# Block 0 of a local-attention kernel weighs whole turned probability tiles: one masked VectorE copy becomes a plain ScalarE copy

## The chip, the cores and the metric

The kernel runs on one NeuronCore of a Trainium2 chip. Its metric is the device time of one execution in microseconds (us), as the median of several. The profile is that of one further execution. Engines are named as the profile names them: PE (TensorE) multiplies matrices into PSUM banks, PEld is its weight load, DVE (VectorE), ACT (ScalarE) and POOL (GpSimd) work on elements, SP only issues transfers (DMAs); ACT can issue transfers too.

## The reference

Input `x` is eight blocks of 512 tokens by 256 channels. What is computed, per block:

```
q, k, v = split(x @ Wqkv)                    # 16 heads of 16 channels, rotary turns on q and k
scores  = q @ k.T / 4, kept where 0 <= query - key <= 127
x1      = layernorm(x + (softmax(scores) @ v) @ Wout)
h       = silu(x1 @ w1.T * s1) * (x1 @ w2.T * s2)          # 1024 wide
h       = gelu(gelu(h @ h1.T * sh1) @ h2.T * sh2)
out     = layernorm(x1 + h @ w3.T * s3)
```

A query tile of 128 tokens therefore needs the keys of its own tile up to the diagonal, and the keys of the tile before it beyond the diagonal: together exactly 128 keys for each query.

## The kernel before, in words

The work is cut into 8 blocks, and the attention of a block into 16 steps: four groups of four heads, and in each group four query tiles (`g, i = divmod(T, 4)`). Step T is a loop index that all five engines share; each engine's program is an unrolled loop over T with its own order inside a step, and semaphores tie them together. Steps 0 to 23 are the ramp: only attention (and the first projections of block 1 and 2) runs, since the feed-forward part of block 0 needs block 0's attention, its output projection and its layer norm. From step `FFN_AT = 24` on, each step also has three pieces of feed-forward matmuls (L892), and from there the PE is given work without a break until the end.

In a step T of the attention, in order of the data:

- PE, `scores(T)` (L802): the scores of four heads into two banks, own tile and tile before side by side. It waits until step T-1's banks have been read (`merged`).
- ACT, `copy_scores(T)` (L1087), only for T not divisible by 4: copies the previous tile's half into `merged_s`. Then `exponentials(T-1)` (L1097): four exponentials with their sums.
- DVE, `merge(T)` (L1343 in the first tile of a group, which has no tile before it; L1348 elsewhere, a predicated copy over ACT's copy): writes one 128x128 tile per head whose entries are the own tile's score on and below the diagonal and the previous tile's score above it. Then the row minimum (L1352). Then `rotations(T)` (L1315 to L1321) in steps 7, 9, 13, 15 and 23, then `masks(T-3)`, then, in some steps, the rest of the list below.
- POOL, `normalise(T-2)` (L1716): multiplies by the inverse sums.
- PE, `prob_transpose(T-3)` (L814): turns the four tiles into the one bank `ps_probT`; it waits for `mask_done` of the tile before. `weigh_behind(T-4)` (L827): multiplies `probT` with v into `ps_head`.
- DVE, `masks(T-3)` (L1362, L1364): the turned tile holds own-tile keys in its lower part and previous-tile keys in its upper part. Two predicated copies put them apart: lower part into `probT[i][:, :, 0:128]`, upper part into `probT[i-1][:, :, 128:256]`. The other halves stay zero, since the tiles are zeroed once at the start and the masks never change.

Other work of the ramp in the same queues: ACT makes `ring_hi` (high parts of feed-forward weights, L1145) in steps 8, 13 and 18, `qk_hi` (L1080) in steps 10 and 16, `wo_hi` (L1283) in step 6 and `head_hi` (L1107) in steps 7, 11, 15, 19; all stand behind the exponentials in a step. POOL makes the matching low parts (`qk_lo` L1673, `ring_lo` L1689, `xT_lo` L1678). `load_xT(2)` (L496) brings block 2's input, issued by SP in step 14; `x_top(2)` on DVE (L1436) and `x_bottom(2)` on POOL split it in step 16. Step 23 ends with `bx_low` on DVE (L1413), which releases the first feed-forward piece. Dummy matmuls (`warm`, L899) fill PE in steps that have no projection: five of 128x512 each.

Of the kernel before, what the change touches and what calls it, by code (L numbers as in the profile page):

```python
# [47 lines left out]

LOAD_2, SPLIT_2 = 14, 16
QK_LOAD = (13 - 16, 13 - 16, 3, 4)  # L50
# [4 lines left out]

WARM_FIRST, WARM_STEP = 14, 5

# [107 lines left out]
def proj_block(T, step):  # L165


    if att_block(T + 1, step) == NB - 1:
        return NB - 1
    b = att_block(T, step)  # L170
    return b if b != NB - 1 else None


# [51 lines left out]
def build(nc, x, xT, wqkv, wout, wffn, wh2, w3, s1, s2, sh1, sh2, s3, cos, sin, lower, upper, bias, ident, out):  # L225
    x_v = x.rearrange("(b t p) d -> b p t d", b=NB, t=NT)
    out_v = out.rearrange("(b t p) d -> b p t d", b=NB, t=NT)
    with ExitStack() as ctx:
# [88 lines left out]
        half1_hi, half1_lo = sb("half1_hi", [P, 2, TB], F32R), sb("half1_lo", [P, 2, TB], F32R)  # L317
        half0 = sb("half0", [P, 2, TB])
        assert cursor[0] <= zone_h0_end

# [55 lines left out]
        qk_in = [sem(f"qk_in{i}") for i in range(NQK)]  # L376
        v_ready = sem("v_ready")
        score_done, copied, merged, low_ready = sem("score_done"), sem("copied"), sem("merged"), sem("low_ready")
        exp_done, probT_done, mask_done = sem("exp_done"), sem("probT_done"), sem("mask_done")
# [67 lines left out]
        def _(sp):  # L447
# [166 lines left out]
            for T in range(STEP_END):  # L614
                if T == LOAD_2:
                    load_xT(2)
                for hf in range(2):
# [91 lines left out]
        def _(pe):  # L709
# [96 lines left out]
            def prob_transpose(T):  # L806

                pe.wait_ge(prob_ready, T + 1)
                if T == 0:
                    pe.wait_ge(v_ready, 2)  # L810
                else:
                    pe.wait_ge(mask_done, T)
                for c in range(GH):
                    mm = pe.transpose(ps_probT[:, c * P:(c + 1) * P], prob[T % NPROB][:, c, :], ident_s[:, :])  # L814
                mm.then_inc(probT_done, 1)

            def weigh(b, hg, j):

                if j == 0:
# [3 lines left out]
                    else:  # L823
                        pe.wait_ge(head_read, NG * b + hg)
                n = 2 * P if j < NT - 1 else P
                for c in range(GH):
                    mm = pe.matmul(ps_head[32 * c:32 * c + 32, j * P:j * P + n],  # L827
                                   v_s[b % 2][:, j, hg * GH + c].rearrange("p d x -> p (d x)"),
                                   probT[j][:, c, 0:n], start=(j == 0), stop=(j == NT - 1),
                                   skip_group_check=True)  # L830
                mm.then_inc(head_done, 1)

            def weigh_behind(T):
# [7 lines left out]
                if tiles:  # L841
                    pe.wait_ge(mask_done, T + 1)
                for j in tiles:
                    weigh(b, s // NT, j)
# [76 lines left out]
            pe.wait_ge(const_in, 16 * N_CONST)  # L921
            pe.wait_ge(zero_set, 6)
            warm(ps_score[0], wq_hi[:, 0, 0:P], wq_hi[:, 1, 0:TB], WARM_FIRST)
            pe.wait_ge(rope_read, 4)

            def attention_step(T):
# [7 lines left out]
                if not uses or T == FFN_AT - 1:  # L934
                    warm(ps_ffn[2], wq_hi[:, 0, 0:P], wq_hi[:, 1, 0:TB], WARM_STEP)
                if T >= LAG_TURN:
# [130 lines left out]
        def _(act):  # L1067
# [23 lines left out]
            def exponentials(T):  # L1091
# [8 lines left out]
                a.then_inc(exp_done, 1)  # L1100

            def head_top(b, hg):

                g = NG * b + hg
                act.wait_ge(head_done, NT * (g + 1))
                wait_count(act, att_in[g % 2], 32 * (g // 2))
                act.activation(head_hi[g % 2][:, :], ps_head[:, :], ACT.Copy).then_inc(head_hi_ready, 1)  # L1107
# [14 lines left out]
            def h0_top(b, m):  # L1122

                act.wait_ge(gate_ready, KH * b + m + 1)
                if b == 0:
                    act.wait_ge(qk_out, QK_STORES)
                    for g in range(WHOLE):
                        act.wait_ge(qk_in[g], qk_count(g))
# [111 lines left out]
            for T in range(STEP_END):  # L1240
                f = (T - FFN_AT) % STEPS
                b = ffn_block(T, f)
                a = att_block(T, TURN_STEP[1] + 1)
                if a is not None and a > 0:
# [11 lines left out]
                if 1 <= T < STEPS * NB + 1:  # L1256
                    exponentials(T - 1)
                for m in HIGH_STEP.get(f, ()):
                    if b is not None:
# [50 lines left out]
        def _(dve):  # L1310
# [43 lines left out]
            def masks(T):  # L1354
# [7 lines left out]
                op = dve.copy_predicated(probT[i][:, :, 0:P], lower_s[:].unsqueeze(1).broadcast_to([P, GH, P]), turned)  # L1362
                if i > 0:
                    op = dve.copy_predicated(probT[i - 1][:, :, P:2 * P],  # L1364
# [133 lines left out]
            dve.wait_ge(const_set, 4)  # L1498
            dve.wait_ge(zero_set, 6)

            for T in range(STEP_END):
# [18 lines left out]
                if T < STEPS * NB:  # L1520
                    merge(T)
                if T < FFN_AT:
                    rotations(T)
# [9 lines left out]
                if a is not None:  # L1533
                    bx_low(a, 0)
                    if a == 0:
                        bx_low(a, 1)
                for hg in range(NG):
                    a = att_block(T, HEAD_STEP[hg])
# [119 lines left out]
        def _(pool):  # L1658
# [107 lines left out]
            for v in v_s:  # L1766
                pool.memset(v[:].rearrange("p t h d x -> p (t h d) x")[:, :, 1], 0.0).then_inc(zero_set, 1)
            qk_bottom(0, 1)
            for T in range(STEP_END):
                f = (T - FFN_AT) % STEPS  # L1770
                b = ffn_block(T, f)
                if LAG_NORM <= T < STEPS * NB + LAG_NORM:
                    normalise(T - LAG_NORM)
                for hf in range(2):
                    a = att_block(T, QK_B[hf] + 1)
# [106 lines left out]
```

## Time and profile before

| quantity | value |
|---|---|
| time, median of 3 runs | 1273.02 us (1270.95 to 1273.19) |
| the profiled execution | 1271.77 us, span 1270.0 us |
| PE busy | 1244.4 us, 98% of the span |
| DVE, ACT, POOL busy | 64%, 51%, 41% |
| first feed-forward matmul (L892) | 106.93 us after the start |

The span is the stretch from the first to the last instruction in the profile. A busy PE includes the dummy matmuls. In the rows below the first number is a start in us from the beginning of the span, the second a duration in us; "x2" merges two instructions of one kind that follow each other; what stands in brackets is the idle time of that engine just before, and what ended it.

### The profile page before, as it was taken

How to read it: one execution, taken by the hardware profiler on the slowest of the kernel's cores; microseconds unless marked ns; L12 is line 12 of the kernel's file. 1: busy time of each engine (PE TensorE's matmuls, PEld its weight loads, DVE VectorE, ACT ScalarE, POOL GpSimd, SP SyncE). 2: the span in 40 equal slices, each digit the busy share in tenths (PEclk: the TensorE clock that was granted, in tenths of full speed). 3: DMA queues.
4: the chain of work that ended last, by engine and by line, in shares of the span. 5: the costliest groups of instructions: out<-in, count | busy, mean ns of one | idle time of the engine just before them, and what ended most of it. 6: DMA issues, size and time to landing. Idle time of an engine off the chain costs nothing.

```text
span 1270.0 us, 21744 instructions
## 1 busy us (share of the span) xinstructions
PE 1244.4 (98%) x7250; PEld 1000.5 (79%) x7250; DVE 812.9 (64%) x1508; ACT 646.5 (51%) x1858; POOL 515.6 (41%) x540
## 2 busy tenths in 40 slices
PE   8989999999999999999999999999999999999997
PEld 6656778778778778778777777888888888888886
DVE  6988768756855865864864862329667457557544
ACT  4765655654653653644653651457465274274332
POOL 4565433532642542543453661429544015114201
PEclk9999999999999999999999999999999999999999
DMA  6783897987786787688589967887885664664521
GB/s 162 207 235 96 254 335 263 238 276 217 215 280 196 229 266 239 193 246 273 184 222 318 368 222 268 307 328 277 310 336 187 228 232 175 210 262 166 174 92 51
DMA packets 110383, 296.50 MB, mean 233 GB/s; under 512 B 13376, under 2 KB 22208, under 8 KB 110144
## 3 DMA queue, kind: packets, MB, share of 16 engines
q1 hardware_dynamic: 110176, 294.98, 71.7%
q8 instruction: 59, 0.97, 0.3%
q14 instruction: 52, 0.43, 0.1%
q10 hardware_dynamic: 96, 0.13, 0.1%
HBM read 205.93 MB, written 80.22 MB: 225 GB/s over the span
## 4 chain that ended last, share of the span: by engine, by line
PE 89%; DMA 4%; DVE 2%; SPq 2%; POOL 1%; issue 1%; ACT 0%; ACTq 0%; DVEq 0%; POOLq 0%
PE bank L892 39%; PE bank L1046 24%; PE bank L980 7%; PE bank L814 5%; PE bank L802 4%; PE bank L827 4%; PE bank L719 3%; PE bank L739 2%; PE bank L728 1%; DMA ring_raw<-in_wffn 1%; DMA xT_raw<-in_xT 1%; DMA ring_lo<-w_lo_d 0%; PE bank L782 0%; PE bank L1021 0%; DMA wq_f<-in_wqkv 0%
## 5 line engine op out<-in xcount | busy, mean ns | idle before, releaser
L1046 PE MATMUL bank<-op_hi,wc 128*128 128x512 f32 x880 | 281.3, 390 | 0.0
L1716 POOL TENSOR_TENSOR prob<-prob,inv 128x512 f32<-128x512 f32 x128 | 133.3, 1043 | 222.2 <-DVE inv L1372 222.1
L892 PE MATMUL bank<-h_hi,ring_hi 128*128 128x512 f32 x512 | 206.2, 403 | 1.5 <-DVE ring_lo L1441 1.1
L892 PE MATMUL bank<-h_hi,ring_lo 128*128 128x512 f32 x512 | 200.2, 391 | 0.0
L892 PE MATMUL bank<-h_lo,ring_hi 128*128 128x512 f32 x512 | 199.4, 389 | 0.0
L1097 ACT ACTIVATE prob<-merged_s,low 128x128 f32<-128x128 f32 x512 | 198.5, 399 | 0.0
L1046 PEld LDWEIGHTS bank<-op_hi,wc 128*128 128x128 f32 x880 | 165.5, 188 | 33.2
L1046 PE MATMUL bank<-op_lo,wc 128*128 128x512 f32 x440 | 171.9, 391 | 0.0
L1087 ACT ACTIVATE merged_s<-bank 128x256 f32<-128x256 f32 x192 | 63.1, 382 | 200.7 <-PE bank L802 200.7
L1450 DVE TENSOR_TENSOR op_lo<-r,op_hi 128x512 fp32r<-128x512 f32 x112 | 96.8, 868 | 48.6 <-ACT op_hi L1178 48.4
L1348 DVE COPY_PREDICATED merged_s<-take_s,bank 128x256 f32<-128x256 uint8 x192 | 73.9, 439 | 76.0 <-ACT merged_s L1087 75.7
L892 PEld LDWEIGHTS bank<-h_hi,ring_lo 128*128 128x128 f32 x512 | 96.1, 188 | 21.2
L892 PEld LDWEIGHTS bank<-h_hi,ring_hi 128*128 128x128 f32 x512 | 96.3, 188 | 20.2 <-DVE ring_lo L1441 1.6
L892 PEld LDWEIGHTS bank<-h_lo,ring_hi 128*128 128x128 f32 x512 | 96.5, 188 | 17.8
L1683 POOL TENSOR_TENSOR h_lo<-h_s,h_hi 128x512 fp32r<-128x512 f32 x64 | 82.3, 1297 | 67.8 <-ACT h_hi L1130 67.7
L1178 ACT ACTIVATE op_hi<-r 128x512 fp32r<-128x512 f32 x112 | 67.5, 619 | 80.1 <-PE bank L1046 77.1
L892 PE MATMUL bank<-bx_hi,ring_hi 128*128 128x512 f32 x256 | 104.5, 408 | 0.5 <-DVE bx_lo L1413 0.4
L1362 DVE COPY_PREDICATED probT<-lower_s,bank 128x512 f32<-128x512 uint8 x128 | 94.0, 734 | 14.5 <-PE bank L814 13.6
L1097 ACT ACTIVATION_READ_ACCUMULATOR prob<-merged_s,low 128x1 f32 x512 | 101.2, 198 | 0.0
L892 PE MATMUL bank<-bx_hi,ring_lo 128*128 128x512 f32 x256 | 100.8, 394 | 0.0
L892 PE MATMUL bank<-bx_lo,ring_hi 128*128 128x512 f32 x256 | 100.1, 391 | 0.0
L1699 POOL TENSOR_SCALAR vareps<-cmeanvar 128x2 f32<-128x2 f32 x16 | 5.7, 356 | 225.8 <-DVE cmeanvar L1399 225.7
(143 smaller groups left out, 2569.6 us busy)
## 6 DMA issues: line engine op xcount, KB each, us to landing
ring_hi<-w_hi_d SPq DMA_DIRECT2D x84, 512.0 KB, 5.7
ring_lo<-w_lo_d SPq DMA_DIRECT2D x84, 512.0 KB, 7.6
wc<-wc_d SPq DMA_DIRECT2D x84, 512.0 KB, 3.4
qk_s<-qk_d SPq DMA_DIRECT2D x120, 192.0 KB, 7.4
h_d<-h_s SPq DMA_DIRECT2D x64, 256.0 KB, 6.1
r<-h_d SPq DMA_DIRECT2D x64, 256.0 KB, 6.1
qk_d<-qk_hi SPq DMA_DIRECT2D x28, 512.0 KB, 6.4
wc_d<-wc SPq DMA_DIRECT2D x28, 512.0 KB, 5.0
```

Source lines behind the costliest of these rows:

```text
L814: mm = pe.transpose(ps_probT[:, c * P:(c + 1) * P], prob[T % NPROB][:, c, :], ident_s[:, :])
L892: mm = pe.matmul(acc[:, :], w, a, start=(first and n == 0), stop=(last and n == 2))
L980: mm = pe.matmul(ps_y[b % 2][t // 2][:, (t % 2) * D:(t % 2 + 1) * D], a, w, start=(u % KH == 0 and t % 2 == 0 and n == 0), stop=(u % KH == ...
L1046: mm = pe.matmul(ps_tile[m][:, :], wt, a, start=(o in OPENS and kk == 0 and n == 0), stop=(kk == QK - 1 and n == 2), skip_group_check=True)
L1087: act.activation(merged_s[T % 2][:, r::2, :], ps_score[r][:, :].rearrange("p (h n) -> p h n", h=2)[:, :, P:2 * P], ACT.Copy).then_inc(copi ...
L1097: a = act.activation(prob[T % NPROB][:, c, :], merged_s[T % 2][:, c, :], ACT.Exp, bias=low[T % 2][:, c:c + 1], scale=-1.0, accum_out=total ...
L1178: act.activation(op_hi[O % NOP][:, kk, :], source[o][:, kk, :], ACT.Copy).then_inc(op_high, 1)
L1348: dve.copy_predicated(dst, take_s[:].unsqueeze(1).broadcast_to([P, 2, P]), src).then_inc(merged, 1)
L1362: op = dve.copy_predicated(probT[i][:, :, 0:P], lower_s[:].unsqueeze(1).broadcast_to([P, GH, P]), turned)
L1450: dve.tensor_tensor(op_lo[O % NOP][:, kk, :], source[o][:, kk, :], op_hi[O % NOP][:, kk, :].bitcast(F32), ALU.subtract).then_inc(op_split, 1)
L1683: pool.tensor_tensor(h0_lo[:, m, :], h0_s[m % 2][:], h0_hi[:, m, :].bitcast(F32), ALU.subtract).then_inc(h0_split, 1)
L1716: pool.tensor_tensor(p[:], p[:], inv[T % 2][:].unsqueeze(2).broadcast_to([P, GH, P]), ALU.mult).then_inc(prob_ready, 1)
```

## The change

In block 0 alone (steps 0 to 15) the upper predicated copy on DVE goes. ACT instead copies the whole turned tile, lower and upper part, into `probT[i-1][:, :, 128:256]` (`plain`). PE weighs that whole tile with the values of tile i-1; what the lower part has thereby been given wrongly is put right by weighing the lower part not with v of tile i but with the difference `vdiff` = v of tile i less v of tile i-1, which POOL computes once in step 1. Around it:

- `plain(T)` waits for `mask_done` of T+1, which is DVE's remaining copy of the same tile; it stands in ACT's step T+3 between the exponentials and the rest. PE's next `prob_transpose` waits for `plain_done` as well, as do the weighings.
- the weighing of tiles 1 and 2 is two sets of four matmuls over 128 columns instead of one set over 256; tile 3 has one set as before.
- before block 1 uses the tiles, POOL zeroes the three right halves (steps 18 to 20), and DVE's first masks of block 1 wait for it (`upper_clear`).
- `load_xT(2)` moves from SP's step 14 to ACT's step 15.
- the dummy matmuls are two instead of five in steps 0 to 7.
- in step 23 DVE's rotations move from before `masks` to after `bx_low`.
- `vdiff` lies where the feed-forward operand h0 lies later, so the first use of h0 waits for the last weighing of block 0.

```diff
-LOAD_2, SPLIT_2 = 14, 16
+LOAD_2, SPLIT_2 = 15, 16
-WARM_FIRST, WARM_STEP = 14, 5
+WARM_FIRST, WARM_STEP, WARM_WHOLE = 14, 5, 2
+def plain_count(T):
+    T = min(T, STEPS - 1)
+    return T - T // NT
@@ sync
-                if T == LOAD_2:
-                    load_xT(2)
@@ tensor: prob_transpose, weigh, weigh_behind
                     pe.wait_ge(mask_done, T)
+                    if T <= STEPS:
+                        wait_count(pe, plain_done, plain_count(T - 1))
+                if b == 0 and j > 0:
+                    pe.wait_ge(vdiff_ready, 1)
+                    for c in range(GH):
+                        mm = pe.matmul(ps_head[32 * c:32 * c + 32, j * P:(j + 1) * P],
+                                       vdiff[:, j - 1, hg * GH + c].rearrange("p d x -> p (d x)"),
+                                       probT[j][:, c, 0:P], start=False, stop=(j == NT - 1), skip_group_check=True)
+                    if j < NT - 1:
+                        for c in range(GH):
+                            mm = pe.matmul(ps_head[32 * c:32 * c + 32, (j + 1) * P:(j + 2) * P],
+                                           v_s[0][:, j, hg * GH + c].rearrange("p d x -> p (d x)"),
+                                           probT[j][:, c, P:2 * P], start=False, stop=False, skip_group_check=True)
+                    mm.then_inc(head_done, 1)
+                    return
@@ scalar
+            def plain(T):
+                g, i = divmod(T, NT)
+                act.wait_ge(mask_done, T + 1)
+                wait_count(act, head_done, NT * (g - 1) + i)
+                act.activation(probT[i - 1][:, :, P:2 * P], ps_probT[:, :].rearrange("p (c n) -> p c n", c=GH),
+                               ACT.Copy).then_inc(plain_done, 1)
+                if T == LOAD_2:
+                    act.wait_ge(misc_done, MISC_NO["B", 1, 1] + 1)
+                    act.dma_start(xT_raw[:], xT[2]).then_inc(xT_in, 16)
...
                     exponentials(T - 1)
+                if LAG_TURN <= T < STEPS + LAG_TURN and (T - LAG_TURN) % NT:
+                    plain(T - LAG_TURN)
@@ vector: masks, the loop
-                if i > 0:
+                if i > 0 and b > 0:
+                    if b == 1 and s < NT:
+                        dve.wait_ge(upper_clear, i)
                     op = dve.copy_predicated(probT[i - 1][:, :, P:2 * P],
                                              upper_s[:].unsqueeze(1).broadcast_to([P, GH, P]), turned)
-                if T < FFN_AT:
+                if T < FFN_AT - 1:
                     rotations(T)
...
+                if T == FFN_AT - 1:
+                    rotations(T)
@@ gpsimd
+                if T == 1:
+                    pool.wait_ge(v_ready, 2)
+                    v = v_s[0][:].rearrange("p t h d x -> p t (h d) x")[:, :, :, 0]
+                    pool.tensor_tensor(vdiff[:].rearrange("p t h d x -> p t (h d) x")[:, :, :, 0], v[:, 1:NT], v[:, 0:NT - 1],
+                                       ALU.subtract).then_inc(vdiff_ready, 1)
+                if T in (18, 19, 20):
+                    j = T - 18
+                    pool.wait_ge(head_done, STEPS - NT + j + 1)
+                    pool.memset(probT[j][:, :, P:2 * P], 0.0).then_inc(upper_clear, 1)
```

## Rows read from the trace of the kernel before

**Rows 1.** Busy time by engine in one stretch of the feed-forward part: x instructions, clock, DMA share.

```profile
300.00:1100.00 800.00, 799.55 (x4585) 647.30 (x4584) 497.16 (x896) 405.80 (x1140) 343.51 (x345) 1.00 0.76 251
```

**Rows 2.** Order of time on DVE, step 5: merge and the two masked copies.

```profile
35.17 0.79 DVE L1348 COPY_PREDICATED merged_s<-take_s,bank 128x256 f32<-128x256 uint8 x2 [0.78 <-ACT merged_s L1087]
...
36.59 0.72 DVE L1362 COPY_PREDICATED probT<-lower_s,bank 128x512 f32<-128x512 uint8 x1
...
37.21 0.71 DVE L1364 COPY_PREDICATED probT<-upper_s,bank 128x512 f32<-128x512 uint8 x1
```

**Rows 3.** Order of time on DVE: the merges that open steps 7 to 17, and 19.

```profile
42.26 0.78 DVE L1348 COPY_PREDICATED merged_s<-take_s,bank 128x256 f32<-128x256 uint8 x2 [0.65 <-ACT merged_s L1087]
...
46.77 0.72 DVE L1343 TENSOR_TENSOR merged_s<-bank,bias_s 128x256 f32<-128x256 f32 x2
...
49.46 0.76 DVE L1348 COPY_PREDICATED merged_s<-take_s,bank 128x256 f32<-128x256 uint8 x2
...
53.36 0.74 DVE L1348 COPY_PREDICATED merged_s<-take_s,bank 128x256 f32<-128x256 uint8 x2
...
56.20 0.78 DVE L1348 COPY_PREDICATED merged_s<-take_s,bank 128x256 f32<-128x256 uint8 x2
...
59.14 0.72 DVE L1343 TENSOR_TENSOR merged_s<-bank,bias_s 128x256 f32<-128x256 f32 x2
...
61.82 0.74 DVE L1348 COPY_PREDICATED merged_s<-take_s,bank 128x256 f32<-128x256 uint8 x2
...
65.72 0.75 DVE L1348 COPY_PREDICATED merged_s<-take_s,bank 128x256 f32<-128x256 uint8 x2
...
68.42 0.75 DVE L1348 COPY_PREDICATED merged_s<-take_s,bank 128x256 f32<-128x256 uint8 x2
...
72.31 0.72 DVE L1343 TENSOR_TENSOR merged_s<-bank,bias_s 128x256 f32<-128x256 f32 x2
...
78.11 0.74 DVE L1348 COPY_PREDICATED merged_s<-take_s,bank 128x256 f32<-128x256 uint8 x2
...
84.68 0.79 DVE L1348 COPY_PREDICATED merged_s<-take_s,bank 128x256 f32<-128x256 uint8 x2 [0.39 <-ACT merged_s L1087]
```

**Rows 4.** Order of time on ACT: the kinds of work that share its queue.

```profile
34.68 0.66 ACT L1087 ACTIVATE merged_s<-bank 128x256 f32<-128x256 f32 x2 [0.42 <-PE bank L802]
...
44.40 0.60 ACT L1107 ACTIVATE head_hi<-bank 128x512 fp32r<-128x512 f32 x1 [0.45 <-PE bank L827]
...
54.77 1.06 ACT L1080 ACTIVATE qk_hi<-rope_p 128x1024 fp32r<-128x1024 f32 x1 [1.27 <-POOL rope_p L1665]
...
61.23 0.40 ACT L1097 ACTIVATE prob<-merged_s,low 128x128 f32<-128x128 f32 x1
...
62.77 1.05 ACT L1145 ACTIVATE ring_hi<-ring_raw 128x1024 fp32r<-128x1024 f32 x1
```

**Rows 5.** Order of time on POOL and on PE, steps 1 and 16 to 18.

```profile
74.88 2.37 POOL L1673 TENSOR_TENSOR qk_lo<-rope_p,qk_hi 128x1024 fp32r<-128x1024 f32 x1 [0.17 <-ACT qk_hi L1080]
...
78.19 2.39 POOL L1678 TENSOR_TENSOR xT_lo<-xT_raw,xT_hi 128x1024 fp32r<-128x1024 f32 x1 [0.94 <-DVE xT_hi L1436]
...
80.53 2.04 POOL L1716 TENSOR_TENSOR prob<-prob,inv 128x512 f32<-128x512 f32 x2
...
23.07 1.42 PE L899 MATMUL bank<-wq_hi 128*128 128x512 f32 x5
...
81.63 1.11 PE L814 MATMUL bank<-ident_s,prob 128*128 128x128 f32 x4 [0.45 <-POOL prob L1716]
```

**Rows 6.** Chain of waits: the transfer of block 2's input.

```profile
68.52 8.87 DMA xT_raw<-in_xT
```

**Rows 7.** Order of time on DVE and PE at the end of the ramp.

```profile
103.80 0.68 DVE L1315 TENSOR_TENSOR rope_p<-bank,cos_s 128x512 f32<-128x512 f32 x1
...
105.61 1.27 DVE L1413 TENSOR_TENSOR bx_lo<-bank,bx_hi 128x512 fp32r<-128x512 f32 x2
...
107.53 0.63 PE L892 MATMUL bank<-bx_hi,ring_lo 128*128 128x512 f32 x1
```

More of the change, by code:

```diff
@@ L318, in build @@
         half0 = sb("half0", [P, 2, TB])
+        vdiff = sb("vdiff", [P, NT - 1, H, HD, 2])
         assert cursor[0] <= zone_h0_end
@@ L377, in build @@
         v_ready = sem("v_ready")
+        plain_done, vdiff_ready = sem("plain_done"), sem("vdiff_ready")
+        upper_clear = sem("upper_clear")
         score_done, copied, merged, low_ready = sem("score_done"), sem("copied"), sem("merged"), sem("low_ready")
@@ L842, in weigh_behind @@
                     pe.wait_ge(mask_done, T + 1)
+                    if b == 0:
+                        wait_count(pe, plain_done, plain_count(T))
                 for j in tiles:
@@ L921, in _ @@
             pe.wait_ge(const_in, 16 * N_CONST)
-            pe.wait_ge(zero_set, 6)
+            pe.wait_ge(zero_set, 7)
             warm(ps_score[0], wq_hi[:, 0, 0:P], wq_hi[:, 1, 0:TB], WARM_FIRST)
@@ L934, in attention_step @@
                 if not uses or T == FFN_AT - 1:
-                    warm(ps_ffn[2], wq_hi[:, 0, 0:P], wq_hi[:, 1, 0:TB], WARM_STEP)
+                    warm(ps_ffn[2], wq_hi[:, 0, 0:P], wq_hi[:, 1, 0:TB],
+                         WARM_WHOLE if T < WHOLE * NT else WARM_STEP)
                 if T >= LAG_TURN:
@@ L1126, in h0_top @@
                     act.wait_ge(qk_out, QK_STORES)
+                    act.wait_ge(head_done, STEPS)
                     for g in range(WHOLE):
@@ L1498, in _ @@
             dve.wait_ge(const_set, 4)
-            dve.wait_ge(zero_set, 6)
+            dve.wait_ge(zero_set, 7)
             for T in range(STEP_END):
@@ L1767, in _ @@
                 pool.memset(v[:].rearrange("p t h d x -> p (t h d) x")[:, :, 1], 0.0).then_inc(zero_set, 1)
+            pool.memset(vdiff[:].rearrange("p t h d x -> p (t h d) x")[:, :, 1], 0.0).then_inc(zero_set, 1)
             qk_bottom(0, 1)
```

## Prediction

> **What bounds the kernel now.** I read the busy times by stretch first, then the chain of waits, then DVE, ACT, POOL and PE in order of time through the ramp. In the feed-forward part the PE is busy for 799.55 of 800 us while DVE has 497 and ACT 406 [rows 1]: nothing that DVE or ACT gain there can move the end. All that the change touches ends by step 23, and what follows the first feed-forward matmul hangs on PE, so the change is worth what it does to the start of that matmul (106.93 us in the table), one for one.
>
> In the ramp the steps are paced by DVE's merges: 2.69 us from step 8 to 9, 2.84 for step 10, 2.68 for step 12, 2.70 for step 14, 3.9 where a rotation adds 1.2 (steps 9, 13, 15), and 5.80 for step 16 [rows 3]. A plain step of 2.70 is DVE's own work without a gap: merge to mask 1.42, two masked copies of 0.62 each (start to start 37.21 - 36.59) and a reciprocal [rows 2]. The 5.80 is a stall: the transfer of block 2's input took 8.87 us from 68.52 [rows 6], so DVE stood until 77.4, about 2.4 us (5.80 less a plain step's 2.70 and 0.7 for the split itself).
>
> **What is removed.** Twelve upper copies of 0.62 us go from DVE: three lie before step 8, nine in steps 8 to 18 (5.6 us). If DVE alone set the pace, a plain step would take 2.1 us. Nine dummies in steps 0 to 2 and six in 5 and 7 go as well, 0.28 us each (1.42 / 5) [rows 5].
>
> **What is added on the path.** The copy on ACT reads 128x512 from PSUM, as `head_hi` does, which took 0.60 us [rows 4]; next instructions on DVE start about 0.1 before the end of the one ahead [rows 2], and I take the same for ACT, so 0.50 start to start. The point is where it stands. In step T ACT has: copy the scores, four exponentials, `plain(T-3)`, the rest. `plain(T-3)` waits for DVE's mask of T-3, which DVE makes in the same step T, behind the merge, and the merge waits for ACT's copy of step T. ACT's next copy of scores is queued behind the wait. So each such step becomes one chain through both engines: copy to merge 0.49 (34.68 to 35.17), merge to mask 1.42 (35.17 to 36.59), mask 0.72, the release (0.06, an estimate: these handovers show under 0.1), plain 0.50. That is 3.19 us against 2.70, although ACT's own work would end early: its copy (0.55) and exponentials (61.23 to 62.77, 1.54) are done 2.1 us after the start of the copy, the mask only after 2.63 [rows 2, 4]. Everything that ACT has behind `plain` in the step is now late too and adds to the chain: `ring_hi` 1.05 - 0.1 in steps 8, 13, 18, `qk_hi` 0.96 in 10 and 16, `wo_hi` 0.5 in 6, the DMA's issue (about 0.5, as ACT's sequencer has it in line) in 15. Before, these ran while DVE was at its second masked copy. A rotation lies between merge and mask and adds its 1.2 as before. Steps 7, 11 and 15 have no plain copy and keep their length.
>
> The two copies of a tile read the same bank. The Trainium skill, PSUM — Partial Sum Buffer, section "PSUM bank collisions raise a hardware error", says that two engines must not access one bank and quadrant at once, reads by ScalarE and VectorE included. By it the wait can't be short-circuited by letting both copies read together; no row of before has ACT and DVE on `ps_probT` at all, so no run here shows it, and the sum stands without it.
>
> **The sum, merge to merge.** All befores are differences of [rows 3].
> - To step 8: the dummies' end set step 1, which comes 0.7 earlier with three fewer; block 1's input split and the first transpose follow DVE's step 1 by as much. From there 5 to 7 took 7.09 and take 3.19 + 3.69 = 6.88. So -0.8 in all.
> - Step 8: 3.19 + 0.95 = 4.14 for 2.69, +1.45. Step 9: 3.19 + 1.2 = 4.39 for 3.90, +0.49. Step 10: 3.19 + 0.96 = 4.15 for 2.84, +1.31. Step 11: 0. Step 12: 3.19 for 2.68, +0.51. Step 13: 3.19 + 1.2 + 0.95 = 5.34 for 3.90, +1.44. Step 14, with the issue of the DMA before the next copy: 3.69 for 2.70, +0.99. Step 15: 0. Together +6.2.
> - Steps 16 to 18 took 84.68 - 72.31 = 12.37. Here the stall of 2.4 goes, but POOL takes its place. `qk_hi` in step 16 ends at 1.42 + 0.72 + 0.06 + 0.50 + 1.06 = 3.76 after the merge of 16; POOL then makes `qk_lo` 2.37, `xT_lo` 2.39 and the product for step 15, 1.02: 9.54 [rows 5]; the transpose (0.6), mask (0.72), plain and `ring_hi` (0.50 + 0.95) and the copy to merge (0.49) bring step 19's merge to 12.85. +0.5. The early transfer is thus hidden by `qk_lo`: before, `qk_lo` began 2.57 after step 16's merge, now 3.8.
> - Steps 19 to 23 keep two masked copies (block 1) and their pace: 0. In step 23 `bx_low` no longer waits for the rotations: from 103.80 to 105.61 lie 1.2 of them and one mask [rows 7]: -1.2; `bx_hi` is ready by then.
>
> -0.8 + 6.2 + 0.5 - 1.2 = +4.7 us.
>
> **Costed at nothing.** The transfer on ACT is issued at about 73, 4 us later than on SP before, and is wanted at step 16's end, some 6.8 us on. Its row of 8.87 would make it 2 late for DVE, of which POOL's `qk_lo` and step 17's 4.15 hide all but 0.8; below, nothing. (The Trainium skill, DMA: Bandwidth & Descriptors, section "Issuing engines are not separate DMA queues", has SP's and ACT's DMAs interleave on the same 16 engines; by it the move buys no bandwidth, and the 8.87 would stand: +0.8 in the sum.) POOL's difference of 768 columns lies between a product of 512 (1.02) and `xT_lo` of 1024 (2.39), in step 1 while POOL waits for DVE's split, nearest 1.8; uncovered it would delay that split's low part by at most 1. The three zeroings, each at most 1.02, stand before `ring_lo`, which waits for ACT; uncovered +1. PE's split weighing adds four small matmuls eight times, between -0.1 and +0.6 us each time beside the PE's waits of a longer step. The new waits on `vdiff_ready`, `upper_clear` and h0 are met steps ahead.
>
> The clock can go either way. It stands at 1.2 GHz after PE has idled: four transposes took 1.11 at 81.63 after a wait for POOL [rows 5], and the first feed-forward matmuls took 0.63 at 107.53 [rows 7], about 0.2 too much for nine of them. With the rotations gone from ahead of `bx_low` the second idle time shrinks and up to 1.7 may come back; in steps 16 to 18 PE waits 3 us for POOL, and the projections of step 19 may run slow, up to 2.5 more. I take 0 for the pair and keep both ends.
>
> The profiled execution took 1271.77 us, 1.25 below the median of 1273.02; the four times shown average 1272.23, and I add to that: **1276.9 us**. On the profiled one alone it would be 1276.5.
>
> **The rivals.**
> - *DVE's relief counts* (faster). ACT idles through most of the ramp and the chain through both engines is slack somewhere, for instance if scores come late anyway. Then 5.6 of DVE's time, the stall's 2.4 and the 1.2 at the end go, and 0.8 early, less 2 for POOL: 1264 us. For it: ACT stands at 51% [table]. Against: the merge rows come back to back, so scores are not late. 0.12.
> - *They cancel.* ACT's late work (`ring_hi`, `qk_hi`; 4.8 us of the sum with the DMA's issue) runs while the next step's scores are awaited, and costs half; then +4.7 - 2.4 - 1.0 from the clock: about 1273.5. For it: PE and ACT exchange over banks whose readers are not all in the rows. 0.25.
> - *PE's clock falls through the lockstep* (slower than forecast). Steps of 4 to 5 us leave PE with 3 us of work; at 1.2 GHz its five dummies, transposes and weighing need about 5.6 and become the pace for two or three steps, 1.5 each: 1281. 0.15.
> - The forecast, +4.7 with its own range 1274.5 to 1279: 0.48.
>
> A change of 0.2% (2.5 us) is about what separates from none here. Faster: the first rival, 0.11 after its near end. Same: the second, and the low end of the forecast, 0.27. Slower: 0.62. The range leaves out most of the first rival and takes in the third: 1271 to 1281.5.
>
> **What would show it.** Right: ACT waits for DVE's L1362 ahead of each plain copy, merges 3.2 or more apart from step 8 on, step 16's merge near 77.7, no stall of DVE for `xT_raw`, POOL's product for step 15 as the late one in step 18, first feed-forward matmul near 111.6. Wrong: merges 2.1 to 2.7 apart with ACT's plain copies ahead of their wait, or a first feed-forward matmul before 107.

## The result, and the profile after

The changed kernel takes 1282.78 us (median of four runs: 1280.65, 1281.27, 1284.30, 1284.33), the kernel before in the same comparison 1272.36: a ratio of 1.0079 with a 95% interval of 1.0066 to 1.0093. It is slower, by 10.4 us where 4.7 were forecast, and it lies above the range (1271.0 to 1281.5). The profiled execution is one of the upper pair: 1284.30 us, span 1282.5, against 1271.77 and 1270.0 before. All differences of rows below are differences of two profiled executions and so add up to 12.5, not to 10.4.

The first feed-forward matmul starts at 119.22 us instead of 106.93, 12.29 later; the other 0.2 lies behind it. So the whole loss is in the ramp, and the merges of DVE say where. They are in order of time, with start, duration, and in brackets the idle time of DVE just before and what ended it; the steps are 8 to 16, and 19:

```profile
51.95 0.72 DVE L1385 TENSOR_TENSOR merged_s<-bank,bias_s 128x256 f32<-128x256 f32 x2
...
55.99 0.78 DVE L1390 COPY_PREDICATED merged_s<-take_s,bank 128x256 f32<-128x256 uint8 x2 [1.90 <-ACT merged_s L1113]
...
60.33 0.78 DVE L1390 COPY_PREDICATED merged_s<-take_s,bank 128x256 f32<-128x256 uint8 x2 [0.95 <-ACT merged_s L1113]
...
64.43 0.78 DVE L1390 COPY_PREDICATED merged_s<-take_s,bank 128x256 f32<-128x256 uint8 x2 [1.90 <-ACT merged_s L1113]
...
68.47 0.73 DVE L1385 TENSOR_TENSOR merged_s<-bank,bias_s 128x256 f32<-128x256 f32 x2
...
71.57 0.78 DVE L1390 COPY_PREDICATED merged_s<-take_s,bank 128x256 f32<-128x256 uint8 x2 [0.95 <-ACT merged_s L1113]
...
76.86 0.77 DVE L1390 COPY_PREDICATED merged_s<-take_s,bank 128x256 f32<-128x256 uint8 x2 [1.90 <-ACT merged_s L1113]
...
80.02 0.78 DVE L1390 COPY_PREDICATED merged_s<-take_s,bank 128x256 f32<-128x256 uint8 x2 [0.96 <-ACT merged_s L1113]
...
83.93 0.72 DVE L1385 TENSOR_TENSOR merged_s<-bank,bias_s 128x256 f32<-128x256 f32 x2
...
97.23 0.79 DVE L1390 COPY_PREDICATED merged_s<-take_s,bank 128x256 f32<-128x256 uint8 x2 [1.89 <-ACT merged_s L1113]
```

Beside [rows 3] three things are to be seen. The merge of step 8 is already 5.18 late (51.95 against 46.77), before ACT's late `ring_hi` and `qk_hi` have taken any part. From there to step 16's merge it takes 31.98 us instead of 25.54. And ahead of nearly every merge stands an idle time of 0.95 or 1.90 that ended with ACT's copy of the scores, where [rows 3] had none in steps 9 to 17. In a table:

| stretch | before | after | difference | forecast |
|---|---|---|---|---|
| start to the merge of step 8 | 46.77 | 51.95 | +5.18 | -0.8 |
| steps 8 to 15 | 25.54 | 31.98 | +6.44 | +6.2 |
| steps 16 to 18 | 12.37 | 13.30 | +0.93 | +0.5 |
| merge of 19 to the first feed-forward matmul | 22.25 | 21.99 | -0.26 | -1.2 |
| together | 106.93 | 119.22 | +12.29 | +4.7 |

ACT's queue in steps 8 and 9, in order of time, shows what these idle times are:

```profile
54.08 0.60 ACT L1135 ACTIVATE probT<-bank 128x512 f32<-128x512 f32 x1 [2.92 <-DVE probT L1404]
54.57 1.05 ACT L1182 ACTIVATE ring_hi<-ring_raw 128x1024 fp32r<-128x1024 f32 x1
55.52 0.65 ACT L1113 ACTIVATE merged_s<-bank 128x256 f32<-128x256 f32 x2
```

The plain copy (L1135) stood 2.92 us until DVE's mask (L1404) of the same step was done; `ring_hi` and the next copy of scores (L1113) were queued behind it, and DVE's merge at 55.99 waited 1.90 for that copy. Over the ramp the wait sums up so, in the view of waits from 20 to 120 us (us in total, times, longest):

```profile
ACT probT L1135 <- DVE probT L1404: 17.4, 12, 2.9
```

All twelve plain copies waited. The stretch before step 8 has another cause. Busy time from 20 to 40 us by engine (PE, PEld, DVE, ACT, POOL with their instructions, then the granted clock, the DMA share and GB/s), first of the kernel before, then of the changed one:

```profile
20.00:30.00 10.00, 9.67 (x60) 6.72 (x57) 6.60 (x15) 6.45 (x30) 5.74 (x4) 1.00 0.73 166
30.00:40.00 10.00, 10.00 (x72) 7.27 (x70) 7.78 (x18) 7.05 (x31) 3.40 (x4) 1.00 0.94 278
```

```profile
20.00:30.00 10.00, 10.00 (x37) 5.77 (x34) 5.41 (x13) 5.04 (x23) 7.93 (x5) 0.60 0.71 166
30.00:40.00 10.00, 10.00 (x48) 8.26 (x47) 4.44 (x10) 5.17 (x20) 2.08 (x2) 0.55 0.95 280
...
60.00:65.00 5.00, 4.90 (x29) 3.53 (x30) 2.73 (x7) 4.52 (x17) 3.41 (x4) 0.50 0.70 228
```

In these 20 us PE is busy nearly all the time in both, but in the changed kernel it gets through 37 and 48 instructions instead of 60 and 72, and the dummies left out are the smaller part of that difference. The granted clock fell from 1.00 to 0.60 and 0.55: for most of this stretch PE stood at the lower of its two levels, 1.2 GHz. Around the fall it had two dummies at a time and the scores of the first steps, which contract over 16 rows only (in PE's order of time, with four places of the later ramp):

```profile
20.50 0.73 PE L924 MATMUL bank<-wq_hi 128*128 128x512 f32 x2
...
21.17 1.96 PE L810 MATMUL bank<-qk_s 16*128 16x256 f32 x8
...
62.86 2.50 PE L924 MATMUL bank<-wq_hi 128*128 128x512 f32 x5
...
93.44 0.97 PE L824 MATMUL bank<-ident_s,prob 128*128 128x128 f32 x4 [2.78 <-POOL prob L1762]
...
105.86 0.35 PE L747 MATMUL bank<-wo_hi,attT_hi 128*128 128x256 f32 x1 [1.01 <-DMA attT_lo<-head_lo]
...
119.22 0.50 PE L917 MATMUL bank<-bx_hi,ring_hi 128*128 128x512 f32 x1 [0.45 <-DVE bx_lo L1457]
119.56 0.40 PE L917 MATMUL bank<-bx_lo,ring_hi 128*128 128x512 f32 x1
```

From 40 to 55 us the clock is back at 1.00. It falls again in step 10, for which the same view of the changed kernel from 60 to 65 us has 0.50 and PE's order of time five dummies in 2.50 us where [rows 5] has 1.42; this is read again below. The page's first part gives the sum from far away: PE's busy time went up by 7 us, from 1244.4 to 1251.5.

### The profile page after: what moved, and what is told of

It reads as the page before. It is cut to its first block, busy times and chain, and to the rows that moved or that the text cites. A ratio compares the mean times of both kernels' runs of the same rounds, so it can differ in the third digit from the quotient of the medians.

```text
span 1282.5 us, 21868 instructions
## 1 busy us (share of the span) xinstructions
PE 1251.5 (98%) x7299; PEld 1006.5 (78%) x7299; DVE 806.6 (63%) x1496; ACT 652.9 (51%) x1870; POOL 519.5 (41%) x545
## 4 chain that ended last, share of the span: by engine, by line
PE 90%; DMA 3%; DVE 3%; SPq 2%; POOL 1%; issue 1%; ACT 1%; ACTq 0%; DVEq 0%; POOLq 0%
PE bank L917 38%; PE bank L1072 23%; PE bank L1006 7%; PE bank L824 5%; PE bank L810 4%; PE bank L850 3%; PE bank L727 3%; PE bank L747 2%; PE bank L736 2%; DMA ring_raw<-in_wffn 1%; PE bank L924 1%; DMA ring_lo<-w_lo_d 0%; PE bank L790 0%; PE bank L1047 0%; DVE probT L1404 0%
## 5 line engine op out<-in xcount | busy, mean ns | idle before, releaser
L1113 ACT ACTIVATE merged_s<-bank 128x256 f32<-128x256 f32 x192 | 63.2, 382 | 192.7 <-PE bank L810 192.7
L1404 DVE COPY_PREDICATED probT<-lower_s,bank 128x512 f32<-128x512 uint8 x128 | 93.9, 734 | 19.2 <-PE bank L824 18.3
```

What stands on the lines that cost most here:

```text
L1113: act.activation(merged_s[T % 2][:, r::2, :], ps_score[r][:, :].rearrange("p (h n) -> p h n", h=2)[:, :, P:2 * P], ACT.Copy).then_inc(copi ...
```

## Experiments

Two theories stood after this. The first: the loss is a sum of two independent causes, the clock that falls with the dummies and the lockstep of ACT and DVE through the plain copy's place in ACT's queue. The rival: one of them is only a companion (the clock falls because of the lockstep, or the lockstep costs only because PE is slow), and with it mended the relief of DVE counts.

### The dummies alone, and the change without that part

`two_dummies_alone` is the kernel before with one line changed:

```diff
-                    warm(ps_ffn[2], wq_hi[:, 0, 0:P], wq_hi[:, 1, 0:TB], WARM_STEP)
+                    warm(ps_ffn[2], wq_hi[:, 0, 0:P], wq_hi[:, 1, 0:TB], 2 if T < WHOLE * NT else WARM_STEP)
```

> The kernel before with two dummies instead of five in steps 0 to 7, nothing else. Clock theory: with fewer dummies PE falls to 1.2 GHz near 21 us, as in the changed kernel, and the 16-row scores and block 1's projections run at half speed; the merge of step 8 comes 4 to 6 us late (51 to 53 instead of 46.8) and the kernel takes 1276.5 to 1278.5 us. Rival, the early loss of the changed kernel comes from the plain copy's wait in steps 4 to 7: then the dummies alone cost nothing and give back up to 0.8, 1271.5 to 1272.5 us, clock 1.0 throughout.

Measured: 1274.27 us, 1.0020 [1.0009, 1.0031] of before. From its windows, and from its orders of time on PE and DVE:

```profile
20.00:30.00 10.00, 9.90 (x40) 6.28 (x38) 6.29 (x15) 5.94 (x27) 5.50 (x4) 0.68 0.66 146
```

```profile
23.05 2.30 PE L802 MATMUL bank<-qk_s 16*128 16x256 f32 x8
```

```profile
50.06 0.72 DVE L1343 TENSOR_TENSOR merged_s<-bank,bias_s 128x256 f32<-128x256 f32 x2
```

The clock falls with nothing changed but the dummies: 0.68, and step 8's merge comes 3.29 later than in [rows 3]. No plain copy is needed for it. Its price in the end is less than its size there: 1.17 us came back in steps 16 to 18 (11.20 instead of 12.37), 0.29 of it in step 16, where DVE waited 1.66 us for block 2's input instead of 2.33, and 0.89 in step 18. The 0.89 can't be put down to the edit: in the profiled execution of the kernel before, the clock stood at 0.54 from 80 to 82 us and step 18 took 3.87, while in the four other kernels with two masked copies on DVE (below) it took 2.98 or 2.99. The median rose by 1.9. The mechanism is shown; its size was forecast too large, both at step 8's merge (4 to 6 us) and in the time (1276.5 to 1278.5).

`changed_five_dummies` is the changed kernel with the dummies restored:

```diff
-WARM_FIRST, WARM_STEP, WARM_WHOLE = 14, 5, 2
+WARM_FIRST, WARM_STEP, WARM_WHOLE = 14, 5, 5
```

> The changed kernel with five dummies in steps 0 to 7 again. Clock theory plus chain through both engines: the clock stays at 2.4 GHz to step 8, merge of step 8 near 46.5, steps 8 to 15 still 32 us long (4.1, 4.4, 4.1, 2.9, 3.2, 5.3, 3.2, 3.9); 1276 to 1278 us. Rival, the wait alone explains all: unchanged at 1281 to 1284 us.

Measured: 1280.10 us, 1.0065 [1.0048, 1.0082]. Its windows, PE, DVE, and its view of waits from 42 to 100 us:

```profile
20.00:30.00 10.00, 9.67 (x57) 6.70 (x58) 6.19 (x15) 6.37 (x29) 7.79 (x5) 1.00 0.71 163
```

```profile
22.41 1.13 PE L810 MATMUL bank<-qk_s 16*128 16x256 f32 x8
...
114.53 0.50 PE L917 MATMUL bank<-bx_hi,ring_hi 128*128 128x512 f32 x1 [0.45 <-DVE bx_lo L1457]
```

```profile
47.39 0.73 DVE L1385 TENSOR_TENSOR merged_s<-bank,bias_s 128x256 f32<-128x256 f32 x2
...
83.88 1.01 DVE L1480 CAST xT_hi<-xT_raw 128x1024 fp32r<-128x1024 f32 x1 [3.54 <-DMA xT_raw<-in_xT]
```

```profile
ACT probT L1135 <- DVE probT L1404: 14.6, 9, 3.1
```

The clock is back at 1.00, the same scores take 1.13 instead of 1.96, and step 8's merge is at 47.39: of the 5.18, 4.56 were the clock. Steps 8 to 15 still take 30.85 us, 5.3 more than before, with PE at full clock all the way: the lockstep stands by itself. In the end the median fell by 2.7 only (4.7 in the profiled executions) and stayed above the 1276 to 1278 us expected, since now block 2's input is the late one: issued on ACT at 73.36, it landed 10.5 us later, and DVE stood 3.54 for it. (From 73 to 84 us the stores of q and k and of feed-forward weights, 512 KB each, were under way too and took 5.3 to 10.7 us.) Both causes are real, and both are partly paid where something else would have waited anyway.

`changed_five_transfer_sp` puts that transfer back to SP's step 14 in the kernel just shown:

```diff
-LOAD_2, SPLIT_2 = 15, 16
+LOAD_2, SPLIT_2 = 14, 16
@@ sync
+                if T == LOAD_2:
+                    load_xT(2)
@@ scalar
-                if T == LOAD_2:
-                    act.wait_ge(misc_done, MISC_NO["B", 1, 1] + 1)
-                    act.dma_start(xT_raw[:], xT[2]).then_inc(xT_in, 16)
```

> The changed kernel with five dummies and with the transfer of block 2's input back on SP in step 14. In the one with the transfer on ACT DVE waited 3.5 us for it (it took 10.5 us beside SP's loads and stores). If the place of the issue is what made it late, the wait shrinks to about 1 and the time falls by 1.5 to 2.5, to 1277.6 to 1278.6 us. Rival, POOL's qk_lo hides the wait: within 0.7 of 1280.1.

Measured: 1278.83 us, 1.0054 [1.0039, 1.0069], 1.3 less than with the transfer on ACT. Steps 8 to 15 take 30.84, as before that edit, and DVE's split of block 2 at 79.74 no longer waits for the transfer. So the move to ACT did not help this change at the place it was made for; with the clock up it cost 1.3 us by the medians, though the two intervals overlap. The first feed-forward matmul is at 112.90.

### Where the plain copy stands in ACT's queue

`plain_at_step_end` has five dummies and the plain copy as the last of its step's list, behind `wo_hi`, `ring_hi` and `qk_hi`:

```diff
-                if LAG_TURN <= T < STEPS + LAG_TURN and (T - LAG_TURN) % NT:
-                    plain(T - LAG_TURN)
                 for m in HIGH_STEP.get(f, ()):
...
                     act.activation(wo_hi[:], wo_f[:], ACT.Copy).then_inc(wattn_hi, 1)
+                if LAG_TURN <= T < STEPS + LAG_TURN and (T - LAG_TURN) % NT:
+                    plain(T - LAG_TURN)
```

> The changed kernel with five dummies, and ACT's plain copy moved to the end of its step, behind the high parts of weights and of q and k (wo_hi, ring_hi, qk_hi), still in the same step. Chain theory: those 0.5 to 0.95 us pieces then run while DVE makes its mask; steps 6, 8, 13 and 18 lose nearly all of them, 10 and 16 about two thirds; the plain steps stay at 3.2; 3 to 5 us faster than the one with the old place, 1272 to 1274 us. Rival, ACT's whole load is the bound and its order makes no difference: within 1 us of the old place.

Measured: 1274.43 us, 1.0023 [1.0012, 1.0034]: 5.7 less than `changed_five_dummies` (3 to 5 were expected), by the order of three instructions on ACT. In its view of waits from 42 to 100 us:

```profile
ACT probT L1135 <- DVE probT L1404: 9.4, 6, 3.7
```

Steps 8 and 13 take 3.11 and 4.35 instead of 4.04 and 5.29: `ring_hi` (1.05) now fills the wait that it stood behind. A plain step keeps its 3.1, as the chain through both engines says.

`plain_next_step` takes the wait away: five dummies, and the copy of tile T-4 behind the copy of scores, one step later, when DVE's mask is long done:

```diff
                     copy_scores(T)
+                if LAG_WEIGH <= T < STEPS + LAG_WEIGH and (T - LAG_WEIGH) % NT:
+                    plain(T - LAG_WEIGH)
                 if 1 <= T < STEPS * NB + 1:
                     exponentials(T - 1)
-                if LAG_TURN <= T < STEPS + LAG_TURN and (T - LAG_TURN) % NT:
-                    plain(T - LAG_TURN)
```

> The changed kernel with five dummies, and ACT's plain copy one step later: behind the copy of scores of the next step, ahead of its exponentials. DVE's mask is then long done and ACT never waits for it ahead of a copy of scores. Chain theory: no step carries the chain; plain steps go to what PE needs with its dummies, 2.8 to 2.9, rotations' steps to 3.3; 1266 to 1270 us, faster than before. Rival, the copy costs by its length on ACT wherever it stands: 1274 to 1277 us.

Measured: 1270.71 us, 0.9984 [0.9974, 0.9993], just above the range expected. The wait is all but gone (same view and stretch):

```profile
ACT probT L1135 <- DVE probT L1404: 0.8, 3, 0.3
```

and it took 9.4 us of the time with it: the lockstep was the larger part of the loss. But the relief of DVE does not show even so: from step 8's merge to step 16's it takes 25.55 us, where the kernel before takes 25.54. Busy time from 46 to 72 us, the kernel before first:

```profile
46.00:72.00 26.00, 22.77 (x169) 14.64 (x168) 25.58 (x56) 20.14 (x84) 18.65 (x14) 1.00 0.73 188
```

```profile
46.00:72.00 26.00, 22.76 (x198) 14.83 (x199) 22.88 (x51) 23.67 (x90) 19.21 (x15) 1.00 0.74 206
```

DVE gave up 2.70 us here and ACT took 3.53. DVE's order of time shows a step that does go at DVE's new pace, and where the gain goes:

```profile
46.79 0.72 DVE L1385 TENSOR_TENSOR merged_s<-bank,bias_s 128x256 f32<-128x256 f32 x2
...
48.87 0.74 DVE L1390 COPY_PREDICATED merged_s<-take_s,bank 128x256 f32<-128x256 uint8 x2
...
55.65 0.78 DVE L1390 COPY_PREDICATED merged_s<-take_s,bank 128x256 f32<-128x256 uint8 x2 [1.10 <-ACT merged_s L1113]
...
58.57 0.69 DVE L1422 TENSOR_TENSOR head_lo<-bank,head_hi 128x512 fp32r<-128x512 f32 x1 [0.60 <-ACT head_hi L1143]
...
59.26 0.73 DVE L1385 TENSOR_TENSOR merged_s<-bank,bias_s 128x256 f32<-128x256 f32 x2
...
67.78 0.78 DVE L1390 COPY_PREDICATED merged_s<-take_s,bank 128x256 f32<-128x256 uint8 x2 [0.56 <-ACT merged_s L1113]
...
72.34 0.75 DVE L1385 TENSOR_TENSOR merged_s<-bank,bias_s 128x256 f32<-128x256 f32 x2 [0.57 <-PE bank L810]
```

Step 8 takes 2.08, the 2.1 that DVE's own work asks for. The 2.70 come back as waits of DVE: 1.10, 0.60 and 0.56 that ended with ACT, 2.26 together, and 0.57 that ended with PE. The first stands ahead of step 11's merge: ACT has `qk_hi` ahead of its copy of scores, and `qk_hi` itself began at 54.24 in ACT's order of time, 0.10 after POOL's sum of step 9's rotations was done. The second, for `head_hi`, follows from it: ACT's plain copy stands behind that copy of scores, PE's transposes wait for the plain copy, and the weighing and `head_hi` come after them. So step 12's merge is back at 59.26, where it was before (59.14), and step 16's at 72.34 (72.31), after the wait for PE. The chain of waits (start, us, what) says for what PE waited:

```profile
54.34 0.96 ACT qk_hi L1106
...
55.37 2.39 POOL qk_lo L1719
...
58.64 5.64 DMA qk_d<-qk_lo
...
65.68 6.08 DMA qk_s<-qk_d
```

`qk_hi` of block 1 can start only behind step 9's rotations; then POOL, a store of q and k and their loads take until PE's scores at 71.80, 17.5 us. In the kernel before PE waited for the end of that path too. PE's order of time there, step 16's scores:

```profile
71.29 0.50 PE L802 MATMUL bank<-qk_s 48*128 48x256 f32 x4 [1.06 <-DMA qk_s<-qk_d]
```

They waited 1.06 us for these loads and were done at 71.79; DVE's merge followed at 72.31 without an idle time ahead of it [rows 3]. So the path of q and k was 0.5 us from being the late one there, and it takes the last 0.57 of the relief; the larger part had gone in the waits for ACT by then.

`plain_next_transfer_sp` is the same with the transfer of block 2's input back on SP (the edit shown above).

> The version with the plain copy one step later and five dummies, with the transfer of block 2's input back on SP in step 14. If the early transfer matters there, DVE stalls in step 16 by 3 us as before and it takes 1271.5 to 1273 us; rival, POOL's qk_lo hides it anyway: within 0.7 of the 1270.7 with the transfer on ACT.

Measured: 1270.75 us, 0.9991 [0.9981, 1.0001], no different. Its chain has the same store (5.63 us from 58.64). PE waited 0.26 for the loads of q and k instead of 1.80, and step 16's merge is at 71.69, 0.65 sooner than with the transfer on ACT and with no idle time of DVE ahead of it: here the path of q and k ends nothing, and the gain on the kernel before is 0.62 of the 2.70. Then block 2's input, 7.17 us from 67.98, kept DVE waiting 1.38, and step 17's merge is at 77.18 in this kernel and 77.19 in the other: the queue of that transfer decides nothing. The first feed-forward matmul is at 104.27 here and at 106.94 there, but from 82 to 86 us the clock was 1.00 here and 0.50 there, and the medians agree; so that difference can't be put down to the edit.

`plain_next_early_rotation` adds to it that step 9's rotations stand ahead of the merge, to start the path of q and k sooner:

```diff
-                if T >= FFN_AT:
+                if T >= FFN_AT or T == 9:
                     rotations(T)
...
-                if T < FFN_AT - 1:
+                if T < FFN_AT - 1 and T != 9:
                     rotations(T)
```

> The version with the plain copy one step later, five dummies and the transfer of block 2's input on SP, with DVE's rotations of step 9 ahead of that step's merge instead of behind it. Theory: what holds the ramp there is the chain that starts at this rotation (POOL's sum, qk_hi, qk_lo, its store, SP's eight loads, the transfer of block 2's input), so the chain and step 17 come 1.4 us earlier and it takes 1269 to 1269.7 us. Rival, PE with five dummies is the pace: no change, 1270.4 to 1271.2.

Measured: 1270.21 us, 0.9986 [0.9976, 0.9997]. That is 0.5 below the kernel without it, inside the spread of either (1268.93 to 1273.96): no difference shown. And the edit did not shorten the path. The rotations start at 48.75 instead of 50.24, but `qk_hi` at 54.15 instead of 54.24, since ACT's exponentials stand ahead of it:

```profile
54.15 1.05 ACT L1108 ACTIVATE qk_hi<-rope_p 128x1024 fp32r<-128x1024 f32 x1
```

DVE waits 1.10 for ACT ahead of step 11's merge as before, and step 16's merge is at 71.60 instead of 71.69. What a shorter path of q and k would give was not tested by this.

### The small edits alone

`rotation_move_alone` is the kernel before with step 23's rotations behind `bx_low`:

```diff
-                if T < FFN_AT:
+                if T < FFN_AT - 1:
                     rotations(T)
...
+                if T == FFN_AT - 1:
+                    rotations(T)
```

> The kernel before with one edit: in step 23 DVE's rotations go behind bx_low. Step sum: first feed-forward matmul at 105.7 instead of 106.9, and up to 1.7 more where its first nine matmuls keep 2.4 GHz; 1269.5 to 1271.3 us. If this gives the 1.6 that the version with the plain copy in the next step gained, the whole-tile weighing itself gains nothing even with its wait hidden. Rival, that version's gain comes from DVE's relief: then this one stays at 1272 to 1272.5.

Measured: 1271.29 us, 0.9987 [0.9978, 0.9997], 1.0 less than before.

```profile
104.72 0.50 PE L892 MATMUL bank<-bx_hi,ring_hi 128*128 128x512 f32 x1 [0.45 <-DVE bx_lo L1413]
105.05 0.39 PE L892 MATMUL bank<-bx_lo,ring_hi 128*128 128x512 f32 x1
```

The first piece starts 2.21 earlier in this execution. Of that 1.19 lies behind step 23's merge and is the edit's, against 1.2 forecast; 1.02 was there before the edit takes any part, most of it in step 18 (2.98 for 3.87). This execution, 1268.34 us, is also the fastest of its ten, 2.95 under their median. The matmuls take 0.39 where [rows 7] had 0.63: with the shorter idle time PE kept its clock. So it was in all ten kernels here that have this edit, 0.39 or 0.40; in the two others without it the second matmul takes 0.63. This is the one part of the change that pays as forecast.

`transfer_on_act_alone` is the kernel before with only block 2's input on ACT's step 15 (the change's edit of SP and ACT, nothing else).

> The kernel before with one edit: the transfer of block 2's input issued by ACT in step 15 instead of by SP in step 14. Step theory: issued near 66.3 instead of 68.5, lands near 74 instead of 77.4, DVE's stall of 2.3 in step 16 goes, but POOL's qk_lo holds xT_lo until 77.3, so only 0.9 of it reaches the transpose of step 18; 1271.4 to 1272.0 us. Rival, it lengthens the loads of q and k that share the 16 engines and costs PE as much in step 16: 1272.3 to 1273.5.

Measured: 1273.51 us, 1.0003 [0.9994, 1.0013]: no gain, as the rival had it. The stall is gone from DVE and has come up on PE, which waits 3.63 for the loads of q and k instead of 1.06:

```profile
73.52 0.80 PE L800 MATMUL bank<-qk_s 48*128 48x256 f32 x4 [3.63 <-DMA qk_s<-qk_d]
```

`both_small_edits` has these two edits together in the kernel before.

> The kernel before with the rotations' move and the transfer on ACT, nothing else (two masked copies on DVE, five dummies). If the whole-tile weighing is worth nothing, this is as fast as the version with the plain copy in the next step or faster: 1269 to 1270.5 us. Rival, DVE's relief is worth its 5.6 less PE's dummies: then this stays 1 to 2 us behind that version, 1271.5 to 1272.5.

Measured: **1269.09 us** (1267.90 to 1270.29), 0.9973 [0.9962, 0.9983].

```profile
72.56 0.50 PE L800 MATMUL bank<-qk_s 48*128 48x256 f32 x4 [2.44 <-DMA qk_s<-qk_d]
```

By its median this is the fastest kernel of the study, 3.2 us under the one before, without whole-tile weighing, and 1.6 under the kernel that has both its edits and whole-tile weighing (`plain_next_step`). So no gain of whole-tile weighing is left to see. That it costs something even there, or that the pair is worth more than the rotations alone, is not certain: in both cases the two intervals overlap.

`small_edits_early_rotation` adds the early rotations of step 9 (the edit shown above) to it.

> The kernel before with the rotations' move of step 23, the transfer on ACT, and the rotations of step 9 ahead of that step's merge; two masked copies on DVE. Same theory: the wait for q and k in step 16 (2.4 us) shrinks by 1.4, but DVE, which works without a gap from step 8 to 15, gains nothing before that; 1268 to 1269 us. Rival, DVE's work is the pace: no change, 1269 to 1269.5.

Measured: 1270.27 us, 0.9982 [0.9972, 0.9991], no gain. PE waited even longer for q and k:

```profile
74.57 0.80 PE L800 MATMUL bank<-qk_s 48*128 48x256 f32 x4 [3.71 <-DMA qk_s<-qk_d]
```

Here too the path was hardly begun sooner: the store of the low parts of q and k starts at 59.00, in `both_small_edits` at 59.09 (this execution stands 0.73 later at step 8's merge). And the store took 6.81 us where the path above shows 5.64: the transfers are not of one length.

## Why the prediction was wrong, point by point

**The step that failed: "To step 8 ... -0.8 in all".** It counted nine dummies as time that PE gets back and asked of them nothing else. Their removal took the clock of the matmuls beside them: 0.60 and 0.55 instead of 1.00 from 20 to 40 us, 16-row scores at 1.96 us instead of 1.13. The stretch came out at +5.18, a miss of 6.0 of the 7.6 by which the sum missed; the run with five dummies gives 4.56 of it back. The prediction did speak of the clock, but only after PE had idled ("in steps 16 to 18", "the second idle time"), and cost that pair at 0. The windows of before showed the dummies as part of a stretch at 1.00, with PE busy for 9.67 of 10 us and 1.42 us a set [rows 5]. They were read as filler that costs, when the clock that they stood beside should have been one of the things costed, with ends far apart.

The Trainium skill, TensorE: Matmul & The Clock Gate, section "What's actually happening", says that "the default state is throttled, and activity releases the throttle". The runs agree in that the clock went with the dummies and came back with them. It went while PE was busy for 10.00 of 10 us, so a full row of the profile is not yet a row at 2.4 GHz.

**The third rival came nearest in time (1281), and the most of its price was elsewhere.** It let the clock fall through the lockstep, in steps of 4 to 5 us, with PE's five dummies as the pace for two or three steps. Such a fall is in the changed kernel: 0.50 from 60 to 65 us, the dummies of step 10 in 2.50, and step 11 at 4.04 for the 2.9 forecast, +1.1. That is one step's worth, not the 4.56 of the early fall, which came (at 3.29) with two dummies and no lockstep as well. It did not need to come either: `changed_five_dummies` has the same waits at 1.00 through steps 8 to 15, and 2.91 for step 11. Whether this fall, which comes and goes, makes the two pairs of times of the changed kernel (1281 and 1284.3) was not tested; the granted clock over the whole execution was 0.988 and 0.987 in the slower pair and 0.991 in the other.

**Right: the lockstep, +6.2.** It came out at +6.44, and at +5.3 with the clock up, from the mechanism named: the plain copy waits for the mask, ACT's next copy of scores behind it. Step by step it holds for 8, 9, 10, 12 and 13 (4.04, 4.34, 4.10, 3.10, 5.29 against 4.14, 4.39, 4.15, 3.19, 5.34). The total hides two misses: step 11, just told, +1.1, and step 14, -0.5 (the rest is -0.3 together). Step 14 took 3.16, not 3.69: the DMA's issue (0.39 at 79.05) ran while ACT worked on and cost nothing.

**Steps 16 to 18: +0.93 for +0.5, by the path named.** Step 16's stall for block 2's input went, and POOL's product was the late one: PE's transposes at 93.44 waited 2.78 us for it. But the term held only because the transfer landed 5.8 us after its issue. With the clock up it was issued as long ahead of step 16's merge (4.88 us in both), took 10.5, and DVE waited 3.54, where at most 0.8 had been allowed to show: the bound of "costed at nothing" was too narrow, and this execution does not show it. The 12.37 of before is itself long by the 0.89 of step 18 told above; beside an execution without that fall of the clock this stretch would show about +1.8, an estimate.

**Steps 19 to the end: -0.26 for -1.2.** The rotations' move gives its 1.2 and the clock (alone 1.19 behind step 23's merge, in the changed kernel 1.18, and 0.40 us a matmul). In the changed kernel most of it is lost again: its output projection waited 1.01 us for the transfer of `attT_lo`, a wait that the prediction did not have. `changed_five_dummies` has the same wait (1.09), and `changed_five_transfer_sp`, one edit away, does not; but `plain_next_step`, with block 2's input on ACT as well, does not have it either. Why that transfer was late stays open.

**DVE's relief (the first rival, 1264).** `plain_next_step` says where it went, even without the lockstep: steps do run at 2.08, but of the 2.70 us 2.26 come back by step 15 as waits that ended with ACT, and 0.57 in step 16 behind the loads of q and k. The prediction ruled this rival down by another reason: merges back to back, so "scores are not late". For DVE that reading holds in the kernel before, but with little to spare in step 16, where PE waited 1.06 and its scores were done 0.52 before the merge.

## What to carry to other kernels

A filler on an engine has a price and may have an office: before it is cut, read the clock of the stretch where it stands, and put the cost of losing it into the range, whatever the busy share says. Work moved to a less busy engine must not wait there, in its queue, for something made in the same step by the engine that it relieves; put it where its input is a step old, which here was worth 9.4 us. And before a bound is lifted, follow what stands next to it to its end, step by step: here DVE had 2.70 us less to do, and waits for ACT and then for PE came up in its place, so that step 16's merge stood at 72.3 whether DVE was relieved or not.

## What the runs showed of the hardware

- PE can be busy for 10.00 of 10 us and hold 1.2 GHz for most of it (0.60). With five dummies a step instead of two the same scores went at 1.00.
- The same transfer of 512 KB on ACT's queue took 5.8 us from issue to landing in the changed kernel, 7.8 in `plain_next_step` and 10.5 in `changed_five_dummies`. In the kernels without the lockstep, PE's wait for the loads of q and k ahead of step 16's scores was 1.80, 2.44, 3.63 and 3.71 us with that transfer on ACT (`plain_next_step`, `both_small_edits`, `transfer_on_act_alone`, `small_edits_early_rotation`), and 1.06, 1.42, 1.43, 0.26 us and none with it on SP (before, `two_dummies_alone`, `rotation_move_alone`, `plain_next_transfer_sp`, `plain_next_early_rotation`). The Trainium skill, DMA: Bandwidth & Descriptors, section "Issuing engines are not separate DMA queues", has the DMAs of all issuers interleave on the same 16 engines; the longer waits agree with it.
- DVE's split of block 2 takes 0.67 to 0.69 us where POOL is idle beside it (0.69 in the kernel before). With POOL's `qk_lo` beside it for 0.46, 0.90, 1.75 and 1.98 us it took 1.01, 1.45, 2.30 and 2.53 (`changed_five_dummies`, `both_small_edits`, `plain_next_step`, `plain_next_early_rotation`): nearly the time alone and the whole overlap. `qk_lo` kept its 2.35 to 2.40 us. That it is POOL that hinders DVE is read from these overlaps; no run took the two apart. In `plain_next_step`:

```profile
74.24 2.39 POOL L1719 TENSOR_TENSOR qk_lo<-rope_p,qk_hi 128x1024 fp32r<-128x1024 f32 x1 [0.17 <-ACT qk_hi L1106]
...
74.88 2.30 DVE L1480 CAST xT_hi<-xT_raw 128x1024 fp32r<-128x1024 f32 x1
```
